# A vision tower on one core: q and k of the second attention phase in three chunks of 128 columns in place of four of 96

## The chip, the cores and the metric

The kernel runs on one core of a Trainium2 chip. The metric is the device time of one execution in microseconds (us). Durations in the rows come from one profiled execution.

## What is computed

64 images of 3 x 224 x 224 become 196 patches each; with a class token that is 64 sequences of 197 rows of 192 features. Two layers follow. The change lies in the attention of the second:

```python
h = tokens(x)                                # 64 x 197 x 192
h = h + attention0(layernorm(h))             # with rotary embedding
h = h + experts0(layernorm(h))               # top-1 of 4 experts, 192 -> 768 -> 192
h = h + attention1(layernorm(h))
h = h + ffn1(layernorm(h))                   # 192 -> 768 -> 192

def attention1(x):                           # 12 heads of 16, causal, no rotary embedding
    q, k, v = x @ wq.T, x @ wk.T, x @ wv.T
    score = causal(q @ k.T * 16 ** -0.5)     # for each head
    return (softmax(score) @ v) @ wo.T
```

All of it is float32.

## The kernel before

The program runs five phases one after the other: attention with the patch embedding (`a0`), routing (`r`), experts (`e`), the second attention (`a1`) and the second feed-forward layer (`f1`). One function, `attention_phase`, writes both attentions; `rope` in it is true for the first and false for the second, and the profile gives both the same names and lines.

The second attention works on 32 pairs of images, 394 rows (`G`) to a pair. A pair passes through stages in consecutive steps of one loop that is written out by hand: tiles of 128 rows are normalized and transposed (`E`), q, k and v are projected (`PR`), row maxima of the scores are found (`M`), probabilities and outputs are formed (`O`), and the result is projected and stored (`Y`). In each step every engine goes through its own list, in the order in which it is written, for up to five pairs at once. On TensorE the list has 16 calls `both(u)`, each a group of scores with the keys on partitions for pair `o` into `ps_c` and a group with the queries on partitions for pair `m` into `ps_b`; the other work stands between them:

```python
both(0)
project_qk(i, 0)
both(1)
project_qk(i, 1)
both(2)
embedding(tile_at(s, 0))
both(3)
project_qk(i, 2)
both(4)
project_qk(i, 3)
both(5)
transpose_maxima(o, 1)
weigh_values(v, 1)
```

(`embedding` does nothing in the second phase.) Precision: an operand of the projections is split into a high and a low part, and `project_qk` (line 770) sums five products into one PSUM tile, `ps_work`, for one chunk `c` of 96 of the 384 columns of q and k. The scores use three bfloat16 parts of q and k. For each chunk ScalarE copies the high part out of `ps_work` (`first_part_of`, line 470) and VectorE subtracts it into `rest` (`rotate`, line 624); the next chunk waits for that. Over two chunks at a time ScalarE forms the middle part (`second_part`, line 476) and GpSimd the last (`third_part`, line 394). So j = 0 stands for q, chunks 0 and 1, and j = 1 for k, chunks 2 and 3.

The parts go to `QT` and `KT`, whose partitions hold 16 features of one part in each of six slots, over a scratch in DRAM. SyncE's queue (SP) issues that in the order of its list: `write` (line 300), one transfer for each j and part, and `stack` (line 310), one for each of six slots for q and six for k. A read waits for the writes of its own j and part; the scores of `both(2)` in the next step wait for all twelve reads (`stacked`). The same list holds the loads of tiles, the loads of the residual and the stores. VectorE's list has one maximum (line 642) for each `both`, which frees a bank of `ps_b`, two banks in turn, and between them the subtractions, the statistics of the tiles and the divisions (`a_ON`, line 656).

Of the kernel before, what the change touches and what calls it, by code (L numbers as in the profile page):

```python
# [117 lines left out]
def attention_phase(nc, name, x_dram, h_in, h_out, scratch, w, tables, embed, experts=None):  # L118

    with ExitStack() as ctx:  # L120
# [10 lines left out]
            return ctx.enter_context(nc.psum_tensor(f"{name}_{n}", shape, dt))  # L131

        rope = tables["rope"] is not None

        ident = sb("ident", [P, P])
        ident_b = sb("ident_b", [P, P], BF16)
# [22 lines left out]
        neg_half = sb("neg_half", [P, 1])  # L159
        xn = [sb(f"xn{u}", [P, D + DB]) for u in range(2)]  # L160
        xs = sb("xs", [P, 3, RING * G])
        rest = sb("rest", [KC, 4, G])
        parts = sb("parts", [KC, 4, 3, G], BF16)
        QT = [sb(f"QT{u}", [P, HEADS, G], BF16) for u in range(RING)]
        KT = [sb(f"KT{u}", [P, HEADS, G], BF16) for u in range(RING)]
        V = [sb(f"V{u}", [P, 2, 2, HEADS, 2 * DH]) for u in range(RING)]
# [82 lines left out]
        def _(sp):  # L249
# [40 lines left out]
            def write(i, j, part):  # L290
                if i is None:
                    return
                if part == HI:
                    sp.wait_ge(hi_done, (2 * i + j + 1) if rope else (4 * i + 2 * j + 2))
                elif part == MID:
                    sp.wait_ge(mid_done, 2 * i + j + 1)
                else:
                    sp.wait_ge(lo_done, 2 * i + j + 1)
                at_least(sp, stacked[i % RING], STACK * (i // RING))
                sp.dma_start(scratch[i % RING, j, part].rearrange("e d h t -> (d h) e t"), parts[:, 2 * j:2 * j + 2, part])\  # L300
                    .then_inc(written[j][part], 16)

            def stack(i, j, part):
                if i is None:
                    return
                sp.wait_ge(written[j][part], 16 * (i + 1))
                dst = (QT, KT)[j][i % RING]
                for slot, wanted in enumerate((Q_SLOTS, K_SLOTS)[j]):
                    if wanted == part:
                        sp.dma_start(dst[slot * DH:(slot + 1) * DH], scratch[i % RING, j, part].rearrange("e d h t -> (e d) h t"))\  # L310
                            .then_inc(stacked[i % RING], 16)

            for n in range(TILE_BUFS - 1):
                load(n)
# [33 lines left out]
        def _(pool):  # L348
# [41 lines left out]
            def third_part(i, j):  # L390
                if i is not None:
                    pool.wait_ge(mid_done, 2 * i + j + 1)
                    at_least(pool, written[j][LO], 16 * i)
                    nc.gpsimd.tensor_tensor(parts[:, 2 * j:2 * j + 2, LO], rest[:, 2 * j:2 * j + 2],  # L394
                                            parts[:, 2 * j:2 * j + 2, MID], ALU.subtract).then_inc(lo_done, 1)

            def maxima(i, g):
                if i is None:
# [39 lines left out]
        def _(act):  # L438
# [17 lines left out]
            def first_part(i, j):  # L456
                if i is None:
                    return
                if rope:
                    at_least(act, written[j][HI], 16 * i)  # L460
                    act.wait_ge(qk_done, 4 * i + 2 * j + 2)
                    nc.scalar.copy(parts[:, 2 * j:2 * j + 2, HI], qk[:, 2 * j:2 * j + 2]).then_inc(hi_done, 1)

            def first_part_of(i, c):
                if i is None or rope:
                    return
                if c % 2 == 0:
                    at_least(act, written[c // 2][HI], 16 * i)
                act.wait_ge(qk_ps, 4 * i + c + 1)
                nc.scalar.copy(parts[:, c, HI], ps_work[0:KC, 0:G]).then_inc(hi_done, 1)  # L470

            def second_part(i, j):
                if i is not None:
                    act.wait_ge(rest_done, (2 * i + j + 1) if rope else (4 * i + 2 * j + 2))
                    at_least(act, written[j][MID], 16 * i)
                    nc.scalar.copy(parts[:, 2 * j:2 * j + 2, MID], rest[:, 2 * j:2 * j + 2]).then_inc(mid_done, 1)  # L476

            def maxima(i, g):
                if i is not None:
# [80 lines left out]
        def _(dve):  # L560
# [48 lines left out]
                last.then_inc(xs_lo, 1)  # L609

            def rotate(i, c):
                if i is None:
                    return
                dve.wait_ge(qk_ps, 4 * i + c + 1)
                if rope:
                    if c % 2 == 0:
                        at_least(dve, qk_done, 4 * (i - 1) + 2 * (c // 2) + 2)
                    nc.vector.tensor_tensor(rq[:, c].rearrange("p e (g t) -> p e g t", g=2),
                                            ps_work[0:KC, None, 0:G].rearrange("p e (g t) -> p e g t", g=2).broadcast_to([KC, 2, 2, TOK]),
                                            turn[:, :, None, :].broadcast_to([KC, 2, 2, TOK]), ALU.mult).then_inc(rope_done, 1)  # L620
                else:
                    dve.wait_ge(hi_done, 4 * i + c + 1)
                    at_least(dve, lo_done, 2 * (i - 1) + c // 2 + 1)
                    nc.vector.tensor_tensor(rest[:, c], ps_work[0:KC, 0:G], parts[:, c, HI], ALU.subtract).then_inc(rest_done, 1)  # L624

            def without_first(i, j):
                if i is not None and rope:
# [83 lines left out]
        def _(pe):  # L711
# [37 lines left out]
            def transpose_tile(n, i):  # L749
                if n is None:  # L750
                    return
                pe.wait_ge(xn_done, n + 1)
                at_least(pe, xs_lo, n)
                if i is not None:
                    pe.wait_ge(rope_done if rope else rest_done, 4 * (i + 1))
                r = rows(n)
                for c in range(2):
                    last = nc.tensor.transpose(ps_work[:, c * P:c * P + r], xn[n % 2][0:r, c * P:(c + 1) * P], ident[0:r, 0:r])
                last.then_inc(xt_ps, 1)

            def project_qk(i, c):
                if i is None:
                    return
                if c == 0:
                    pe.wait_ge(xs_lo, pair_end(i))
                else:
                    pe.wait_ge(rope_done if rope else rest_done, 4 * i + c)
                at = i % RING * G
                for n, (ws, x) in enumerate(PRODUCTS):
                    last = mm(ps_work[0:KC, 0:G], wqk[:, ws, c * KC:(c + 1) * KC].bitcast(F32R), xs[:, x, at:at + G].bitcast(F32R),  # L770
                              start=(n == 0), stop=(n == len(PRODUCTS) - 1))
                last.then_inc(qk_ps, 1)

# [889 lines left out]
def build(nc, t, out):  # L1663

    def dram(name, shape):
        return nc.dram_tensor(name, shape, F32, kind="Internal").ap()

    h_embed, h_attn0, h_experts, h_attn1 = (dram(n, [IMG * TOK, D]) for n in ("h_embed", "h_attn0", "h_experts", "h_attn1"))
    scratch = nc.dram_tensor("scratch", [RING, 2, 3, 2, DH // 2, HEADS, G], BF16, kind="Internal").ap()
    rows = EXPERTS * capacity() + SPARE_TILES * TS  # L1670
    sorted_x, sorted_y = dram("sorted_x", [rows, D]), dram("sorted_y", [n_tiles() * TS, D])
    tables0 = {"ident": t["ident"], "rope": t["rope"]}
    tables1 = {**t, "rope": None}
    with ExitStack() as ctx:
        passed = [ctx.enter_context(nc.semaphore(f"passed_{e}")) for e in ("sp", "pool", "dve", "pe")]
        with nc.cleanup_on_exit():
            attention_phase(nc, "a0", t["patches"], h_embed, h_attn0, scratch, {"tok": t["w_tok"], "qkv": t["wqkv0"], "o": t["wo0"]},
                            tables0, True)
        index_all = ctx.enter_context(nc.sbuf_tensor("index_all", [P, 4 * -(-TILES // 4)], I32))
        table = ctx.enter_context(nc.sbuf_tensor("table", [1, 2, n_tiles()], I32))  # L1680
        with ExitStack() as weights:
            resident = {k: weights.enter_context(nc.sbuf_tensor(f"experts_{k}", shape, F32)) for k, shape in (
                ("w1", [P, EXPERTS, 2, HIDDEN]), ("b1", [P, EXPERTS, HC]), ("w2", [P, EXPERTS, HC * D]), ("b2", [P, EXPERTS, D]))}
            route_phase(nc, "r", passed, h_attn0, sorted_x, (index_all, table), tables1, 
                        {"wg": t["wg"], "bg": t["bg"], "w1": t["w1_0"], "b1": t["b1_0"],
                         "w2": t["w2_0"].rearrange("p e c n -> p e (c n)"), "b2": t["b2_0"]}, resident)
            expert_phase(nc, "e", passed, sorted_x, sorted_y, table, tables1, resident)
        attention_phase(nc, "a1", h_attn0, h_experts, h_attn1, scratch, {"qkv": t["wqkv1"], "o": t["wo1"]}, tables1, False,
                        (sorted_y, index_all))
        ffn_phase(nc, "f1", passed, h_attn1, out,  # L1690
                  {"w1": t["w1_1"], "b1": t["b1_1"], "w2": t["w2_1"], "b2": t["b2_1"], "alpha_e": t["alpha_e"], "alpha_r": t["alpha_r"]},
                  tables1)
# [86 lines left out]
```

## Time and profile before

| | |
|---|---|
| median of 3 runs | 3394.2 us (3388.61 to 3395.06) |
| profiled execution | 3394.47 us, its span 3392.6 us |
| busy in the span | TensorE 87%, VectorE 57%, ScalarE 39%, GpSimd 28% |
| granted TensorE clock, mean | 0.93 |

The span runs from the first instruction to the last. PE is TensorE's matmuls, PEld its weight loads, DVE VectorE, ACT ScalarE, POOL GpSimd, SP SyncE. Times in the rows count from the start of the span. The granted clock is the share of full speed that the chip gave TensorE.

### The profile page before, as it was taken

To read this page: it belongs to the slowest core of one execution; us is meant where nothing else is said; L and a number is where in the kernel's file an instruction comes from. 1 tells how busy PE (TensorE), PEld (TensorE's weight loads), DVE (VectorE), ACT (ScalarE), POOL (GpSimd) and SP (SyncE) were. 2 spreads that over 40 slices of the span, in tenths; PEclk is the share of its full clock that TensorE was granted. 3 is DMA by queue.
4 is the path that set the end of the run, shared out by engine and by line. 5 is a ranking of instruction groups with operands and counts; after the bars stand their busy time and mean duration, and the time that the engine had idled before them with its cause. 6 is when DMAs were issued, how large, how long until landed. Compare 5 with 4: busy or idle time off the path is not lost. (4 is left out here: it accounts for less than half of the span.)

```text
span 3392.6 us, 73793 instructions
## 1 busy us (share of the span) xinstructions
PE 2938.4 (87%) x27030; PEld 2593.1 (76%) x27030; DVE 1925.0 (57%) x4983; ACT 1325.6 (39%) x2996; POOL 936.7 (28%) x1645
## 2 busy tenths in 40 slices
PE   4889989899899968499999388888888888779999
PEld 3777778787777767499999367777777677679999
DVE  3667667676676657533333266666666666344443
ACT  1344434444344411133333144444445444423333
POOL 4333233233332237400000433333333333100010
PEclk8899999999999965599999679999999999989999
DMA  4666656656666443212121266675666676311111
GB/s 124 137 156 143 151 140 149 156 139 150 148 145 149 96 161 110 89 51 59 57 58 56 64 132 140 143 142 125 143 145 135 131 148 134 87 39 49 49 52 38
DMA packets 323505, 383.31 MB, mean 113 GB/s; under 512 B 57346, under 2 KB 293282, under 8 KB 310914
## 3 DMA queue, kind: packets, MB, share of 16 engines
q1 hardware_dynamic: 308738, 358.08, 45.5%
q0 software_dynamic: 9472, 19.38, 2.2%
q8 instruction: 189, 3.10, 0.4%
q10 hardware_dynamic: 4992, 1.82, 0.3%
q14 instruction: 114, 0.93, 0.1%
HBM read 247.55 MB, written 129.76 MB: 111 GB/s over the span
## 5 line engine op out<-in xcount | busy, mean ns | idle before, releaser
L642 DVE TENSOR_REDUCE a_mx<-a_ps_b 128x2 f32<-128x394 f32 (+1 forms) x1024 | 569.9, 562 | 315.3 <-PE a_ps_b L730 305.5
L452 ACT ACTIVATE a_probs<-a_ps_c 128x394 f32<-128x394 f32 (+1 forms) x1024 | 511.7, 505 | 425.5 <-PE a_ps_c L730 421.9
L770 PE MATMUL a_ps_work<-a_xs,a_wqk 128*96 128x394 f32 x1280 | 308.0, 373 | 119.5 <-DVE a_xs L607 45.2
L725 PE MATMUL a_ps_b<-a_KT,a_QT 96*128 96x197 bf16 (+1 forms) x3072 | 362.6, 228 | 17.8 <-DVE a_mx L642 9.5
L725 PE MATMUL a_ps_c<-a_QT,a_KT 99*128 99x197 bf16 (+1 forms) x3072 | 365.3, 229 | 2.9 <-DMA a_QT<-a_mT 1.5
L770 PEld LDWEIGHTS a_ps_work<-a_xs,a_wqk 128*96 128x96 f32 x1280 | 198.7, 171 | 195.7 <-DVE a_rest L624 71.4
L730 PE MATMUL a_ps_b<-a_mask_q,a_ident_b 128*128 128x256 bf16 (+1 forms) x1024 | 306.1, 299 | 0.0
L730 PE MATMUL a_ps_c<-a_mask_k,a_ident_b 128*128 128x256 bf16 (+1 forms) x1024 | 304.9, 298 | 0.0
L725 PEld LDWEIGHTS a_ps_b<-a_KT,a_QT 96*128 96x128 bf16 (+1 forms) x3072 | 248.2, 110 | 58.5 <-DVE a_mx L642 18.5
L725 PEld LDWEIGHTS a_ps_c<-a_QT,a_KT 99*128 99x128 bf16 (+1 forms) x3072 | 215.6, 109 | 85.0 <-issue 48.9
L394 POOL TENSOR_TENSOR a_parts<-a_rest,a_parts 96x788 bf16<-96x788 f32 x128 | 201.5, 1574 | 222.0 <-ACT a_parts L476 221.7
L746 PE MATMUL a_ps_front<-a_w_tok,a_patches 128*128 128x192 f32 x1188 | 217.4, 334 | 28.6 <-DVE a_wv L571 24.7
L1585 ACT ACTIVATE e_hid<-e_ps_up,e_b 128x384 f32<-128x384 f32 x222 | 129.1, 582 | 273.8 <-PE e_ps_up L1640 230.4
L403 POOL TENSOR_SCALAR a_nm<-a_mx 128x24 f32<-128x24 f32 x128 | 38.7, 302 | 698.6 <-DVE a_mx L642 698.6
L1657 PE MATMUL e_ps_y<-e_w,e_hid 128*128 128x192 f32 x1332 | 226.4, 329 | 1.3 <-ACT e_hid L1585 0.7
L1657 PEld LDWEIGHTS e_ps_y<-e_w,e_hid 128*128 128x128 f32 x1332 | 215.4, 190 | 10.1 <-ACT e_hid L1585 10.1
L746 PEld LDWEIGHTS a_ps_front<-a_w_tok,a_patches 128*128 128x128 f32 x1188 | 198.0, 196 | 30.4 <-issue 30.3
L1044 ACT ACTIVATE f_hid<-f_ps_up,f_b 128x384 f32<-128x384 f32 x198 | 115.3, 582 | 248.1 <-PE f_ps_up L1151 248.1
L1640 PE MATMUL e_ps_up<-e_xT,e_w 128*128 128x384 f32 x1110 | 205.6, 343 | 6.7 <-DVE e_xT L1616 6.7
L1170 PE MATMUL f_ps_y<-f_w,f_hid 128*128 128x192 f32 x1188 | 201.9, 329 | 1.2 <-ACT f_hid L1044 0.7
L1640 PEld LDWEIGHTS e_ps_up<-e_xT,e_w 128*128 128x128 f32 x1110 | 194.6, 190 | 7.1 <-DVE e_xT L1616 7.1
L1170 PEld LDWEIGHTS f_ps_y<-f_w,f_hid 128*128 128x128 f32 x1188 | 192.1, 190 | 9.2 <-ACT f_hid L1044 9.2
(182 smaller groups left out, 5569.3 us busy)
## 6 DMA issues: line engine op xcount, KB each, us to landing
scratch<-a_parts SPq DMA_DIRECT2D x384, 147.8 KB, 4.7
a_QT<-scratch SPq DMA_DIRECT2D x384, 147.8 KB, 4.7
a_KT<-scratch SPq DMA_DIRECT2D x384, 147.8 KB, 4.1
a_patches<-in_patches SPq DMA_DIRECT2D x99, 480.0 KB, 5.0
h_attn<-a_y SPq DMA_DIRECT2D x128, 96.0 KB
e_x<-sorted_x SPq DMA_DIRECT2D x37, 288.0 KB, 2.8
sorted_y<-e_y SPq DMA_DIRECT2D x37, 288.0 KB, 2.2
f_h<-h_attn SPq DMA_DIRECT2D x33, 288.0 KB, 3.0
```

Source lines behind the costliest of these rows:

```text
L394: nc.gpsimd.tensor_tensor(parts[:, 2 * j:2 * j + 2, LO], rest[:, 2 * j:2 * j + 2], parts[:, 2 * j:2 * j + 2, MID], ALU.subtract).then_inc( ...
L452: nc.scalar.activation(dst[:, heads[0]:heads[0] + n], ps_c[k % 2][0:size, 0:n * width].rearrange("p (h q) -> p h q", h=n), ACT.Exp, scale= ...
L642: nc.vector.tensor_reduce(mx[0:size, g, t, heads[0]:heads[0] + n], ps_b[k % 2][0:size, 0:n * width].rearrange("p (h q) -> p h q", h=n), AX ...
L725: mm(bank[0:l1 - l0, n * width:(n + 1) * width], left[0:depth, hd, at + l0:at + l1], right[0:depth, hd, at + r0:at + r1], start=(n == 0), ...
L730: return mm(out, ident_b[0:l1 - l0, 0:l1 - l0], rhs, start=False, stop=True, skip_group_check=True)
L746: last = mm(ps_front[:, 0:D], patches[u][:, c * P:(c + 1) * P], w_tok[:, c], start=(c == 0), stop=(c == PC - 1))
L770: last = mm(ps_work[0:KC, 0:G], wqk[:, ws, c * KC:(c + 1) * KC].bitcast(F32R), xs[:, x, at:at + G].bitcast(F32R), start=(n == 0), stop=(n ...
L1044: nc.scalar.activation(hid[p % 2][:, m], ps_up[m % UP_BANKS][:, 0:TS], ACT.Gelu_apprx_tanh, bias=b1[:, m:m + 1]).then_inc(gelu_done, 1)
L1170: last = mm(ps_y[:, k // 2, (k % 2) * D:(k % 2 + 1) * D], hid[p % 2][:, m, k * P:(k + 1) * P], w2[:, m], start=(m == 0), stop=(m == HC - 1))
L1585: nc.scalar.activation(hid[p][:, m], ps_up[m % UP_BANKS][:, 0:TS], ACT.Gelu, bias=b1[p][:, m:m + 1])\
L1640: last = mm(ps_up[m % UP_BANKS][:, 0:TS], w1[p][:, ws, m * P:(m + 1) * P].bitcast(F32R), xT[p][:, xs].bitcast(F32R), start=(n == 0), stop= ...
L1657: last = mm(ps_y[:, k // 2, (k % 2) * D:(k % 2 + 1) * D], hid[p][:, m, k * P:(k + 1) * P], w2[p][:, m], start=(m == 0), stop=(m == HC - 1))
```

## The change

In the second attention `project_qk` makes three chunks of 128 columns. The columns are ordered anew on the host: a chunk holds 8 heads, for each of the 16 features of a head those 8. Chunks 0 and 1 (all of q and a third of k) form the first group, chunk 2 the second. The tiles `rest` and `parts` have 128 partitions and three chunks. The high part and the rest are made three times a step; the middle and last parts are made for two chunks and then for one. The scratch has a tensor of its own for this phase, with q and k in one dimension; a part is written by chunk, in one transfer each, and the reads of k wait for both groups' writes. The first attention keeps its shapes.

```diff
+        CHUNKS, CH = (4, KC) if rope else (3, P)
+        group_end = (2, CHUNKS)
+        WRITES = (16, 16) if rope else (32, 16)
...
-        rest = sb("rest", [KC, 4, G])
-        parts = sb("parts", [KC, 4, 3, G], BF16)
+        rest = sb("rest", [CH, CHUNKS, G])
+        parts = sb("parts", [CH, CHUNKS, 3, G], BF16)
...
-                sp.dma_start(scratch[i % RING, j, part].rearrange("e d h t -> (d h) e t"), parts[:, 2 * j:2 * j + 2, part])\
-                    .then_inc(written[j][part], 16)
+                if rope:
+                    sp.dma_start(scratch[i % RING, j, part].rearrange("e d h t -> (d h) e t"), parts[:, 2 * j:2 * j + 2, part])\
+                        .then_inc(written[j][part], 16)
+                    return
+                for c in range(2 * j, group_end[j]):
+                    sp.dma_start(scratch[i % RING, part, :, 8 * c:8 * (c + 1)], parts[:, c, part]).then_inc(written[j][part], 16)
...
-                sp.wait_ge(written[j][part], 16 * (i + 1))
+                for group in (j,) if rope else range(j + 1):
+                    sp.wait_ge(written[group][part], WRITES[group] * (i + 1))
                 dst = (QT, KT)[j][i % RING]
+                rows = (scratch[i % RING, j, part].rearrange("e d h t -> (e d) h t") if rope else
+                        scratch[i % RING, part, :, HEADS * j:HEADS * (j + 1)])
...
-                    nc.gpsimd.tensor_tensor(parts[:, 2 * j:2 * j + 2, LO], rest[:, 2 * j:2 * j + 2],
-                                            parts[:, 2 * j:2 * j + 2, MID], ALU.subtract).then_inc(lo_done, 1)
+                    group = slice(2 * j, group_end[j])
+                    nc.gpsimd.tensor_tensor(parts[:, group, LO], rest[:, group], parts[:, group, MID], ALU.subtract)\
+                        .then_inc(lo_done, 1)
...
-                if i is None or rope:
+                if i is None or c >= CHUNKS or rope:
                     return
...
-                nc.scalar.copy(parts[:, c, HI], ps_work[0:KC, 0:G]).then_inc(hi_done, 1)
+                nc.scalar.copy(parts[:, c, HI], ps_work[0:CH, 0:G]).then_inc(hi_done, 1)
...
-                    nc.scalar.copy(parts[:, 2 * j:2 * j + 2, MID], rest[:, 2 * j:2 * j + 2]).then_inc(mid_done, 1)
+                    nc.scalar.copy(parts[:, 2 * j:group_end[j], MID], rest[:, 2 * j:group_end[j]]).then_inc(mid_done, 1)
...
-                    nc.vector.tensor_tensor(rest[:, c], ps_work[0:KC, 0:G], parts[:, c, HI], ALU.subtract).then_inc(rest_done, 1)
+                    nc.vector.tensor_tensor(rest[:, c], ps_work[0:CH, 0:G], parts[:, c, HI], ALU.subtract).then_inc(rest_done, 1)
...
-                    last = mm(ps_work[0:KC, 0:G], wqk[:, ws, c * KC:(c + 1) * KC].bitcast(F32R), xs[:, x, at:at + G].bitcast(F32R),
+                    last = mm(ps_work[0:CH, 0:G], wqk[:, ws, c * CH:(c + 1) * CH].bitcast(F32R), xs[:, x, at:at + G].bitcast(F32R),
...
+    scratch1 = nc.dram_tensor("scratch1", [RING, 3, DH, 2 * HEADS, G], BF16, kind="Internal").ap()
...
+            order = np.arange(2 * D).reshape(3, P // DH, DH).transpose(0, 2, 1).reshape(-1)
+            qk = np.concatenate([q.T, k.T], axis=1)[:, order]
```

The counts that waits compare with (4 chunks a pair before, 3 now; 16 a write group before, 32 and 16 now) follow.

## Rows read from the trace of the kernel before

**Rows 1.** The page, busy us and share of the span, by engine.
```profile
PE 2938.4 (87%) x27030; PEld 2593.1 (76%) x27030; DVE 1925.0 (57%) x4983; ACT 1325.6 (39%) x2996; POOL 936.7 (28%) x1645
```

**Rows 2.** Windows: stretch, length, busy PE, PEld, DVE, ACT, POOL, clock, DMA, GB/s.
```profile
1927.69:2899.00 971.31, 841.84 (x9246) 686.28 (x9247) 615.97 (x1573) 462.47 (x1149) 346.23 (x648) 0.94 0.66 136
...
2387.92:2419.29 31.37, 28.09 (x311) 23.07 (x311) 19.88 (x52) 15.24 (x38) 11.11 (x21) 0.95 0.73 154
2419.29:2449.37 30.08, 26.48 (x311) 21.77 (x311) 19.83 (x52) 15.14 (x38) 11.11 (x21) 1.00 0.64 136
```

**Rows 3.** Waits of PE, 2005 to 2889 us: us in total, times, longest.
```profile
PE a_ps_work L770 <- DVE a_rest L624: 36.0, 55, 0.9
PE a_ps_o L844 <- DVE a_ON L656: 32.9, 29, 1.9
```

**Rows 4.** Timeline of PE: start us, us, engine, line, what, [idle before <-releaser].
```profile
2424.07 1.14 PE L770 MATMUL a_ps_work<-a_xs,a_wqk 128*96 128x394 f32 x5
2425.05 0.35 PE L725 MATMUL a_ps_c<-a_QT,a_KT 99*128 99x197 bf16 x2
...
2426.49 1.13 PE L770 MATMUL a_ps_work<-a_xs,a_wqk 128*96 128x394 f32 x5 [0.70 <-DVE a_rest L624]
2427.46 0.34 PE L725 MATMUL a_ps_c<-a_QT,a_KT 99*128 99x197 bf16 x2
...
2427.76 0.34 PE L725 MATMUL a_ps_b<-a_KT,a_QT 96*128 96x197 bf16 x2
...
2452.76 0.34 PE L725 MATMUL a_ps_c<-a_QT,a_KT 99*128 99x197 bf16 x2
...
2453.34 0.34 PE L725 MATMUL a_ps_c<-a_QT,a_KT 99*128 99x197 bf16 x2
```

**Rows 5.** Timeline of PE, the first pair's third and fourth chunk.
```profile
1934.09 1.95 PE L770 MATMUL a_ps_work<-a_xs,a_wqk 128*96 128x394 f32 x5 [1.24 <-DVE a_rest L624]
1937.28 1.96 PE L770 MATMUL a_ps_work<-a_xs,a_wqk 128*96 128x394 f32 x5 [1.24 <-DVE a_rest L624]
```

**Rows 6.** Weight loads of lines 770 and 1151: ns min/median/max, first and last start.
```profile
L770 PEld LDWEIGHTS a_ps_work<-a_xs,a_wqk x195: 159/161/165, 2360.3 to 2641.5; 128*96 128x96 f32 x195
...
L1151 PEld LDWEIGHTS f_ps_up<-f_xT,f_w1s x750: 187/188/192, 3004.3 to 3297.2; 128*128 128x128 f32 x188
```

**Rows 7.** The chain that ended last, matmuls of line 1151: start us, us.
```profile
3016.67 5.21 PE f_ps_up L1151 x30
```

**Rows 8.** Groups by line, 2000 to 2900 us: count | busy, mean ns | idle before.
```profile
L394 POOL TENSOR_TENSOR a_parts<-a_rest,a_parts 96x788 bf16<-96x788 f32 x59 | 92.8, 1572 | 93.4 <-ACT a_parts L476 93.4
...
L624 DVE TENSOR_TENSOR a_rest<-a_ps_work,a_parts 96x394 f32<-96x394 f32 x116 | 65.5, 565 | 117.8 <-PE a_ps_work L770 112.6 <-ACT a_parts L470 3.9
...
L470 ACT CAST a_parts<-a_ps_work 96x394 bf16<-96x394 f32 x116 | 56.0, 483 | 171.6 <-PE a_ps_work L770 171.6
```

**Rows 9.** Timeline of DVE, maxima around the third chunk.
```profile
2425.28 0.53 DVE L642 TENSOR_REDUCE a_mx<-a_ps_b 128x2 f32<-128x394 f32 x1
...
2426.36 0.56 DVE L642 TENSOR_REDUCE a_mx<-a_ps_b 128x2 f32<-128x394 f32 x1
```

**Rows 10.** Lines 310 and 300 on SP, 2360 to 2660 us: issue ns, then landing.
```profile
DMA to landing us min/median/max: 3.1/4.3/6.3
...
L300 SPq DMA_DIRECT2D scratch<-a_parts x60: 317/367/1425, 2361.9 to 2654.3; - x60
...
DMA to landing us min/median/max: 2.5/4.5/6.3
```

**Rows 11.** Timeline of SP's queue, a middle part's write and the last reads.
```profile
2430.54 0.32 SPq L300 DMA_DIRECT2D scratch<-a_parts  x1
...
2443.62 2.43 SPq L310 DMA_DIRECT2D a_KT<-scratch  x3
```

More of the change, by code:

```diff
@@ L293, in write @@
                 if part == HI:
-                    sp.wait_ge(hi_done, (2 * i + j + 1) if rope else (4 * i + 2 * j + 2))
+                    sp.wait_ge(hi_done, (2 * i + j + 1) if rope else (CHUNKS * i + group_end[j]))
                 elif part == MID:
@@ L305, in stack @@
                     return
-                sp.wait_ge(written[j][part], 16 * (i + 1))
+                for group in (j,) if rope else range(j + 1):
+                    sp.wait_ge(written[group][part], WRITES[group] * (i + 1))
                 dst = (QT, KT)[j][i % RING]
+                rows = (scratch[i % RING, j, part].rearrange("e d h t -> (e d) h t") if rope else
+                        scratch[i % RING, part, :, HEADS * j:HEADS * (j + 1)])
                 for slot, wanted in enumerate((Q_SLOTS, K_SLOTS)[j]):
                     if wanted == part:
-                        sp.dma_start(dst[slot * DH:(slot + 1) * DH], scratch[i % RING, j, part].rearrange("e d h t -> (e d) h t"))\
-                            .then_inc(stacked[i % RING], 16)
+                        sp.dma_start(dst[slot * DH:(slot + 1) * DH], rows).then_inc(stacked[i % RING], 16)
             for n in range(TILE_BUFS - 1):
@@ L392, in third_part @@
                     pool.wait_ge(mid_done, 2 * i + j + 1)
-                    at_least(pool, written[j][LO], 16 * i)
-                    nc.gpsimd.tensor_tensor(parts[:, 2 * j:2 * j + 2, LO], rest[:, 2 * j:2 * j + 2],
-                                            parts[:, 2 * j:2 * j + 2, MID], ALU.subtract).then_inc(lo_done, 1)
+                    at_least(pool, written[j][LO], WRITES[j] * i)
+                    group = slice(2 * j, group_end[j])
+                    nc.gpsimd.tensor_tensor(parts[:, group, LO], rest[:, group], parts[:, group, MID], ALU.subtract)\
+                        .then_inc(lo_done, 1)
             def maxima(i, g):
@@ L459, in first_part @@
                 if rope:
-                    at_least(act, written[j][HI], 16 * i)
+                    at_least(act, written[j][HI], WRITES[j] * i)
                     act.wait_ge(qk_done, 4 * i + 2 * j + 2)
@@ L464, in first_part_of @@
             def first_part_of(i, c):
-                if i is None or rope:
+                if i is None or c >= CHUNKS or rope:
                     return
                 if c % 2 == 0:
-                    at_least(act, written[c // 2][HI], 16 * i)
-                act.wait_ge(qk_ps, 4 * i + c + 1)
-                nc.scalar.copy(parts[:, c, HI], ps_work[0:KC, 0:G]).then_inc(hi_done, 1)
+                    at_least(act, written[c // 2][HI], WRITES[c // 2] * i)
+                act.wait_ge(qk_ps, CHUNKS * i + c + 1)
+                nc.scalar.copy(parts[:, c, HI], ps_work[0:CH, 0:G]).then_inc(hi_done, 1)
             def second_part(i, j):
                 if i is not None:
-                    act.wait_ge(rest_done, (2 * i + j + 1) if rope else (4 * i + 2 * j + 2))
-                    at_least(act, written[j][MID], 16 * i)
-                    nc.scalar.copy(parts[:, 2 * j:2 * j + 2, MID], rest[:, 2 * j:2 * j + 2]).then_inc(mid_done, 1)
+                    act.wait_ge(rest_done, (2 * i + j + 1) if rope else (CHUNKS * i + group_end[j]))
+                    at_least(act, written[j][MID], WRITES[j] * i)
+                    nc.scalar.copy(parts[:, 2 * j:group_end[j], MID], rest[:, 2 * j:group_end[j]]).then_inc(mid_done, 1)
             def maxima(i, g):
@@ L611, in rotate @@
             def rotate(i, c):
-                if i is None:
+                if i is None or c >= CHUNKS:
                     return
-                dve.wait_ge(qk_ps, 4 * i + c + 1)
+                dve.wait_ge(qk_ps, CHUNKS * i + c + 1)
                 if rope:
@@ L621, in rotate @@
                 else:
-                    dve.wait_ge(hi_done, 4 * i + c + 1)
+                    dve.wait_ge(hi_done, CHUNKS * i + c + 1)
                     at_least(dve, lo_done, 2 * (i - 1) + c // 2 + 1)
-                    nc.vector.tensor_tensor(rest[:, c], ps_work[0:KC, 0:G], parts[:, c, HI], ALU.subtract).then_inc(rest_done, 1)
+                    nc.vector.tensor_tensor(rest[:, c], ps_work[0:CH, 0:G], parts[:, c, HI], ALU.subtract).then_inc(rest_done, 1)
             def without_first(i, j):
@@ L754, in transpose_tile @@
                 if i is not None:
-                    pe.wait_ge(rope_done if rope else rest_done, 4 * (i + 1))
+                    pe.wait_ge(rope_done if rope else rest_done, CHUNKS * (i + 1))
                 r = rows(n)
@@ L761, in project_qk @@
             def project_qk(i, c):
-                if i is None:
+                if i is None or c >= CHUNKS:
                     return
@@ L766, in project_qk @@
                 else:
-                    pe.wait_ge(rope_done if rope else rest_done, 4 * i + c)
+                    pe.wait_ge(rope_done if rope else rest_done, CHUNKS * i + c)
                 at = i % RING * G
                 for n, (ws, x) in enumerate(PRODUCTS):
-                    last = mm(ps_work[0:KC, 0:G], wqk[:, ws, c * KC:(c + 1) * KC].bitcast(F32R), xs[:, x, at:at + G].bitcast(F32R),
+                    last = mm(ps_work[0:CH, 0:G], wqk[:, ws, c * CH:(c + 1) * CH].bitcast(F32R), xs[:, x, at:at + G].bitcast(F32R),
                               start=(n == 0), stop=(n == len(PRODUCTS) - 1))
@@ L1687, in build @@
             expert_phase(nc, "e", passed, sorted_x, sorted_y, table, tables1, resident)
-        attention_phase(nc, "a1", h_attn0, h_experts, h_attn1, scratch, {"qkv": t["wqkv1"], "o": t["wo1"]}, tables1, False,
+        attention_phase(nc, "a1", h_attn0, h_experts, h_attn1, scratch1, {"qkv": t["wqkv1"], "o": t["wo1"]}, tables1, False,
                         (sorted_y, index_all))
@@ L1739, in stacked, with projections @@
         return np.ascontiguousarray(np.stack([w[:P], np.concatenate([w[P:], w[P:]])], axis=1))
-    def projections(q, k, v):
-        order = np.concatenate(qk_features())
-        return stacked(np.concatenate([q.T[:, order], k.T[:, order], v.T], axis=1))
+    def projections(q, k, v, pairwise):
+        if pairwise:
+            order = np.concatenate(qk_features())
+            qk = np.concatenate([q.T[:, order], k.T[:, order]], axis=1)
+        else:
+            order = np.arange(2 * D).reshape(3, P // DH, DH).transpose(0, 2, 1).reshape(-1)
+            qk = np.concatenate([q.T, k.T], axis=1)[:, order]
+        return stacked(np.concatenate([qk, v.T], axis=1))
     def every_partition(v):
@@ L1760 @@
         "patches": patches, "w_tok": chunks(x["L0_tok_W"].T, P),
-        "wqkv0": projections(x["L0_attn_W_q"], x["L0_attn_W_k"], x["L0_attn_W_v"]), "wo0": chunks(x["L0_attn_W_o"].T, KC),
-        "wqkv1": projections(x["L1_attn_wq"], x["L1_attn_wk"], x["L1_attn_wv"]), "wo1": chunks(x["L1_attn_wo"].T, KC),
+        "wqkv0": projections(x["L0_attn_W_q"], x["L0_attn_W_k"], x["L0_attn_W_v"], True), "wo0": chunks(x["L0_attn_W_o"].T, KC),
+        "wqkv1": projections(x["L1_attn_wq"], x["L1_attn_wk"], x["L1_attn_wv"], False), "wo1": chunks(x["L1_attn_wo"].T, KC),
         "w1_0": np.stack([stacked(x["L0_ffn_W1"][e]) for e in range(EXPERTS)], axis=1),
```

## The prediction

> **What bounds the kernel now.** I began with the busy line of the page: TensorE is the busiest engine [rows 1]. The change touches one phase alone, so I went to the stretches next. The second attention phase projects its 32 pairs of images between 1927.69 and about 2899 us; there TensorE is busy 842 of 971 us, VectorE 616, ScalarE 462, GpSimd 346 [rows 2]. Two neighbouring steps follow under it: a step (one pair through the loop) is 30.08 us where the granted clock is 1.00 and 31.37 us where it is 0.95 [rows 2]. TensorE runs its list in the order written, so a step is TensorE's work plus the places where it stands still for someone. The view of waits names them: 36.0 us in 55 waits for VectorE's `a_rest` at line 770, against 32.9 us for `a_ON` at line 844 [rows 3]. The first is the projection of q and k: all its chunks go through one PSUM tile, `ps_work`, so chunk c+1 starts only when ScalarE has taken the high part of chunk c and VectorE the rest.
>
> The timeline of one step shows what a chunk costs [rows 4]. The third chunk starts at 2424.07, and the scores behind it (`both(4)`) at 2425.05: its five matmuls hold TensorE 0.98 us. One `both` is 0.58 us long (2452.76 to 2453.34). `both(4)` is therefore over at 2425.05 + 0.58 = 2425.63; the fourth chunk starts at 2426.49, after a wait of which the row gives 0.70 us; `both(5)` starts at 2427.46.
>
> **The change part by part.** *The fourth chunk goes, with its wait.* After the third chunk and `both(4)`, TensorE goes straight to `both(5)`: 2425.63 in place of 2427.46, so 1.83 us less a step (0.97 of matmuls, 0.86 of standing still). The first pair has no scores to put between its chunks: there the third starts at 1934.09 and the fourth at 1937.28, 3.19 us apart [rows 5], and this is what it saves. Sum: 31 x 1.83 + 3.19 = 59.9 us.
>
> *The three chunks that stay get wider weights, 128 columns for 96.* The moving side is unchanged: 394 columns for each of five products. What a chunk then costs I read from the last phase, whose matmuls of the same type have 128 x 128 weights [rows 6]: a load takes 188 ns against 161 here, and yet 30 such matmuls with 384 moving columns pass in 5.21 us [rows 7], 174 ns apiece, less than one load. So the loads lie beside the matmuls; 174 x 394/384 = 178 ns, which is no more than the 0.98/5 = 196 ns of a chunk now. Lower bound of the cost: nothing. What may show is the first load of a chunk, behind which nothing runs yet: 27 ns x 3 x 32 = 2.6 us. The upper bound is that every load is waited for: 27 ns x 15 x 32 = 13 us. I take the 2.6, since the row with 128 columns is the same operation and shows no more.
>
> The Trainium skill (TensorE: Matmul & The Clock Gate, section LDWEIGHTS) says that a weight load takes a time proportional to its columns. By it four chunks of 96 and three of 128 load for equally long, 384 columns a product, and a chain of matmuls paced by its loads would gain nothing from the change but the wait; the rival below works that out. The rows show that load time does rise, but by 17% for a third more columns, and hidden.
>
> *The splits.* ScalarE's copy of a chunk (483 ns) and VectorE's subtraction (565 ns) fall from four a step to three; the second group is one chunk, so its middle part on ScalarE and its last part on GpSimd (1572 ns for two chunks) are about half as long [rows 8]. The three left run on 128 partitions for 96, with the same 394 elements on each; I count no difference, as the time of the two-chunk GpSimd operation against its element count a partition, 1572/788, is what a partition costs. Bounds for GpSimd: nothing to a third more, 0.5 us a step, which lies in its idle time. None of this is on TensorE's path except the wait already counted: those engines are idle a third of the time or more. Does the next work stand ready 1.83 us sooner? The scores of `both(5)` on `a_ps_b` need the maximum of two banks before: that one starts at 2425.28 and takes 0.53, so it is done at 2425.81 [rows 9]. They started at 2427.76 [rows 4], and would now at 2425.93: ready by 0.12 us. The maximum behind the third chunk's subtraction starts at 2426.36 and is done at 2426.92 [rows 9], well ahead of the following scores, which stand behind the transposed maxima and the weighted values. From there on every chain (middle part, outputs, statistics of the next tiles) starts at something that TensorE itself finishes, so it moves with it.
>
> *The writes and reads of the scratch.* Each of the three parts goes out in three transfers of one chunk where it went in two of two chunks: nine for six a step, the same bytes; the twelve reads stay. The three more issues stand on SP's queue at 0.37 us each (the median at line 300), 1.1 us a step [rows 10]. Behind them in the same queue wait the reads, the next tile's load, and the stores. The one that matters is the last read: `both(2)` of the next step wants it. It is issued in the group that starts at 2443.62 and takes 2.43, so it is out by 2446.05 [rows 11], and lands 4.3 us later (median of line 310 [rows 10]), 2450.35. `both(2)` starts at 2452.76 [rows 4]: 2.4 us to spare. The chain of writes begins with the middle part, issued at 2430.54 [rows 11], behind the maxima that move with TensorE, so what the step loses it loses too. Of the 2.4 us the three issues take 1.1; 1.3 are left. With the longest landing there, 6.3, it would miss by 0.7 now and then. Cost taken: nothing; covered by this margin.
>
> *The granted clock.* One step of the two shown is 1.29 us longer at 0.95 [rows 2]. Steps of another length meet those drops otherwise, and I know no way to say how. If half of 28 steady steps pay now, none would save 18 us more and all would cost 18 us. I take zero.
>
> Sum: 59.9 - 2.6 = 57.3 us off. The profiled execution took 3394.5 us in all (span 3392.6), and the median is 3394.2, so both stand for the same: 3394.2 - 57.3 = 3337.
>
> **The rivals.**
> *Loads set the pace (chance 0.08).* If each matmul had to wait for its load, a load rose by a third as the columns do, from 161 to 215 ns, and the 35 ns between load and pace (196 - 161) stayed, five matmuls would take 1.25 us in place of 0.98. Three chunks then lose 0.81 us of the 1.83, and 1.02 are left: 31 x 1.02 + 2.4 for the first pair = 34, so 3360. Against it are the 188 ns [rows 6] and the 174 ns [rows 7].
>
> *VectorE takes over behind the third chunk (0.10).* The margin of 0.12 us at `both(5)` is thin. If the maximum comes later, the scores wait, and with them the maxima's transposes; half the gain gone gives 3394 - 29 = 3365. For it: the maximum stands behind the statistics of a tile. Against: what runs on VectorE before that maximum is unmoved, and behind it a subtraction of 565 ns is gone.
>
> *No gain (0.05).* The wait for the scratch takes exactly what the chunk gave: the chain of transfers grows by 2.4 + 1.83 = 4.2 us, 3394.
>
> *Slower by the scratch (0.06).* Beyond 4.2 us the step gets longer. It happens if one more landing comes in series, because the reads of k's parts now wait for both groups' writes: 1.1 us of issues and 4.5 us of a landing (median of line 300 [rows 10]) make 5.6, a wait of 5.6 - 2.4 = 3.2 a step, 1.4 more than is saved: 30 x 1.4 = 42, 3436. Against it: the first group's writes are issued long before the second's, and stand ahead of them in the same queue.
>
> **How the numbers follow.** My forecast, 3337, has 0.71, with its own range 3316 to 3358 (clock 18 to each side, 3 below for no cost of the loads). The two partial gains (3360 and 3365) lie on the upper side with 0.18 together. The range 3314 to 3366 holds the forecast and both; the 0.11 above are left out, and some on each side for what I did not see. A measurement of this kernel tells 0.2%, about 7 us, from no change. Faster: 0.71 + 0.18 = 0.89; same 0.05; slower 0.06.
>
> **What would show it.** After: line 770's matmuls from 640 to 480 in the phase, 196 ns apart or less, with loads near 188; steady steps near 28.25 us at a clock of 1.00; waits for `a_rest` at this line down from 36 us to about half; the wait for `a_ON` as before; no wait of `a_ps_b` for a transfer of `scratch`. I would be wrong by the clock if full-clock steps are 28.25 us and the sum is not; by the loads if matmuls of a chunk stand 215 ns apart; by the scratch if `both(2)` waits for a DMA; by VectorE if `both(5)` waits for `a_mx`.

## The result, and the profile after

| | before | changed |
|---|---|---|
| median | 3394.6 us (3388.6 to 3395.6, 4 runs) | 3331.6 us (3330.0 to 3333.5, 4 runs) |
| profiled execution, span | 3392.6 us | 3328.2 us |

The ratio is 0.9818, 95% interval 0.9801 to 0.9835: 63 us, or 1.8%, less. The forecast was 3337, with a range of 3314 to 3366.

The lines that answer to those of before follow; the new line numbers are some ten higher. First the page: TensorE is still the busiest, and lost 50 us of work [rows 1].

```profile
PE 2888.8 (87%) x26870; PEld 2569.7 (77%) x26870; DVE 1905.5 (57%) x4951; ACT 1302.9 (39%) x2964; POOL 914.7 (27%) x1645
```

Windows of the changed kernel: two steps next to each other, and the 28 steps from the fourth pair's first chunk to the last pair's (columns as in [rows 2]).

```profile
2381.64:2410.03 28.39, 25.45 (x305) 21.43 (x305) 19.30 (x51) 14.46 (x37) 10.42 (x21) 1.00 0.76 151
2410.03:2438.43 28.40, 25.43 (x306) 21.45 (x306) 19.30 (x51) 14.46 (x37) 10.44 (x21) 1.00 0.74 149
...
2003.52:2817.94 814.42, 727.26 (x8545) 611.61 (x8545) 544.26 (x1413) 406.23 (x1037) 293.48 (x592) 0.97 0.72 148
```

The same 28 steps of the kernel before:

```profile
2013.67:2882.38 868.71, 766.52 (x8684) 628.47 (x8684) 559.55 (x1441) 426.03 (x1065) 312.64 (x592) 0.97 0.67 138
```

A full-clock step went from 30.08 [rows 2] to 28.37 us (28.35 to 28.40 in most steps), 1.71 us less. Both of the two steps shown now run at a clock of 1.00, where one of two ran at 0.95 before. The 28 steps together lost 868.71 - 814.42 = 54.3 us. Of that 28 x 1.71 = 47.9 is the shorter step; the other 6.4 are steps that are no longer lengthened: 14 of the 28 were 0.8 us or more over the full-clock length before, 7 are after.

The waits of PE from 2003 us to 2825: us in total, times, longest.

```profile
PE a_ps_o L854 <- DVE a_ON L666: 31.6, 28, 1.1
...
PE a_ps_work L780 <- DVE a_rest L634: 16.7, 27, 1.0
...
PE a_ps_b L735 <- DMA a_KT<-scratch: 0.4, 1, 0.4
```

The wait for the rest of a chunk is less than half of what it was, the wait for `a_ON` is as before [rows 3], and in the 28 steps the scratch makes TensorE wait once. It does so once more at each end of the phase, where fewer pairs are in work: in the second pair's step (the kernel before, 1927 to 2013 us, then the changed one, 1924 to 2003) and in the step behind the last pair's (2883 to 2960 us, then 2818 to 2895):

```profile
PE a_ps_b L725 <- DMA a_KT<-scratch: 2.7, 1, 2.7
PE a_ps_b L735 <- DMA a_KT<-scratch: 4.9, 1, 4.9
```
```profile
PE a_ps_b L725 <- DMA a_KT<-scratch: 2.7, 1, 2.7
PE a_ps_b L735 <- DMA a_KT<-scratch: 3.9, 1, 3.9
```

The timeline of PE shows the third chunk with `both(4)` and `both(5)` close behind it, where the fourth chunk and its wait stood [rows 4]; the last two lines are the two groups of `both(2)` in the next step.

```profile
2414.90 1.17 PE L780 MATMUL a_ps_work<-a_xs,a_wqk 128*128 128x394 f32 x5
2415.91 0.34 PE L735 MATMUL a_ps_c<-a_QT,a_KT 99*128 99x197 bf16 x2
...
2416.49 0.34 PE L735 MATMUL a_ps_c<-a_QT,a_KT 99*128 99x197 bf16 x2
...
2416.78 0.34 PE L735 MATMUL a_ps_b<-a_KT,a_QT 96*128 96x197 bf16 x2
...
2441.87 0.35 PE L735 MATMUL a_ps_c<-a_QT,a_KT 99*128 99x197 bf16 x2
...
2442.17 0.33 PE L735 MATMUL a_ps_b<-a_KT,a_QT 96*128 96x197 bf16 x2
```

Weight loads of the wider chunks (ns min/median/max) and the splits (mean ns after the bar), answering [rows 6] and [rows 8]:

```profile
L780 PEld LDWEIGHTS a_ps_work<-a_xs,a_wqk x120: 186/188/193, 2381.6 to 2588.4; 128*128 128x128 f32 x120
```
```profile
L404 POOL TENSOR_TENSOR a_parts<-a_rest,a_parts 128x394 bf16<-128x394 f32 (+1 forms) x56 | 68.4, 1222 | 34.2 <-ACT a_parts L486 34.2
...
L634 DVE TENSOR_TENSOR a_rest<-a_ps_work,a_parts 128x394 f32<-128x394 f32 x84 | 47.8, 569 | 78.4 <-PE a_ps_work L780 70.9 <-ACT a_parts L480 3.5 <-issue 1.6
...
L480 ACT CAST a_parts<-a_ps_work 128x394 bf16<-128x394 f32 x84 | 40.9, 487 | 128.9 <-PE a_ps_work L780 128.9
```

The loads take 188 ns, as in the last phase, and ScalarE's copy and VectorE's subtraction on 128 partitions cost what they did on 96 [rows 8]. GpSimd's 1222 ns is the mean of two shapes: by itself the operation on two chunks takes 1573, as before, and the one on a single chunk 870.

VectorE's maximum ahead of `both(5)`, from the timeline of DVE, and SP's writes and last reads, from its timeline and from the view of line 308 (issue in ns, then landing):

```profile
2416.12 0.53 DVE L652 TENSOR_REDUCE a_mx<-a_ps_b 128x2 f32<-128x394 f32 x1
```
```profile
2419.55 1.16 SPq L308 DMA_DIRECT2D scratch<-a_parts  x2
...
2435.90 1.23 SPq L320 DMA_DIRECT2D a_KT<-scratch  x3
```
```profile
L308 SPq DMA_DIRECT2D scratch<-a_parts x77: 517/539/1650, 2362.8 to 2596.6; - x77
...
DMA to landing us min/median/max: 2.2/4.3/6.8
```

The maximum is done at 2416.65, 0.13 us before the scores at 2416.78 that need it. A write takes SP 0.54 us where it took 0.37 [rows 10].

The last reads are out by 2437.13; with 4.3 us to land (the median there too) that is 2441.43. What waits for them is the second group of `both(2)`, on `ps_b`, for the pair just projected; its first group, on `ps_c`, belongs to another pair. The second group starts at 2442.17, so this sum leaves 0.74 us, where the same sum for the kernel before leaves 2453.06 - 2450.35 = 2.7. (The prediction and the expectations below count to the first group: 2.4 and 0.4.) The sum is also on the low side, since the landing time counts from the start of an issue and not from its end. For the reads of 2378.3 to 2379.6 the trace has the landing itself, 4.0 us at most, so by 2383.6; the scores that want them start at 2385.43, 1.8 us later and without a wait.

### The profile page after: what moved, and what is told of

Read it like the earlier page. It is cut to its first block and busy times, and to the rows that moved or that the text cites. A ratio compares the mean times of both kernels' runs of the same rounds, so it can differ in the third digit from the quotient of the medians.

```text
span 3328.2 us, 73569 instructions
## 1 busy us (share of the span) xinstructions
PE 2888.8 (87%) x26870; PEld 2569.7 (77%) x26870; DVE 1905.5 (57%) x4951; ACT 1302.9 (39%) x2964; POOL 914.7 (27%) x1645
## 5 line engine op out<-in xcount | busy, mean ns | idle before, releaser
L780 PE MATMUL a_ps_work<-a_xs,a_wqk 128*96 128x394 f32 (+1 forms) x1120 | 269.6, 372 | 101.9 <-DVE a_xs L617 49.0
L780 PEld LDWEIGHTS a_ps_work<-a_xs,a_wqk 128*96 128x96 f32 (+1 forms) x1120 | 184.4, 182 | 160.7 <-DVE a_xs L617 66.0
L404 POOL TENSOR_TENSOR a_parts<-a_rest,a_parts 96x788 bf16<-96x788 f32 (+2 forms) x128 | 179.1, 1399 | 160.9 <-ACT a_parts L486 160.9
## 6 DMA issues: line engine op xcount, KB each, us to landing
a_QT<-scratch SPq DMA_DIRECT2D x384, 147.8 KB, 4.5
a_KT<-scratch SPq DMA_DIRECT2D x384, 147.8 KB, 4.1
scratch<-a_parts SPq DMA_DIRECT2D x192, 147.8 KB, 4.6
scratch<-a_parts SPq DMA_DIRECT2D x288, 98.5 KB, 4.2
```

What stands on the lines that cost most here:

```text
L404: nc.gpsimd.tensor_tensor(parts[:, group, LO], rest[:, group], parts[:, group, MID], ALU.subtract)\
L780: last = mm(ps_work[0:CH, 0:G], wqk[:, ws, c * CH:(c + 1) * CH].bitcast(F32R), xs[:, x, at:at + G].bitcast(F32R), start=(n == 0), stop=(n ...
```

## Experiments

The first four ran on one chip against the kernel before, then 3389.8 us; the next four on another, where it took 3395.7. Step lengths are those at a granted clock of 1.00. The code shows the lists of the second attention; the branches that leave the first attention as it was are left out.

### A fourth chunk's matmuls without its wait

```diff
-                for n, (ws, x) in enumerate(PRODUCTS):
+                for n, (ws, x) in [(n, p) for _ in range(1 if rope or c < 2 else 2) for n, p in enumerate(PRODUCTS)]:
```

> The changed kernel, but the five products of the third chunk are computed twice into the same tile before it is read: a fourth chunk's matmuls come back, its wait does not. Theory (the gain is 0.97 us of matmuls and 0.86 us of waiting a step, both on TensorE's path): the full-clock step goes from 28.37 to 29.35 us, 32 x 0.98 = 31 us more, 3363. Rival (the matmuls were hidden and the wait alone was paid): within 5 us of 3332. Of the clock: the number of steps that are about 1.3 us longer may change with the length of the step, up to 20 us either way.

3365.6 us, 0.9936 (0.9917 to 0.9954) of the kernel before. The windows show two steps of it; the timeline of PE shows the ten matmuls of the third chunk.

```profile
2459.13:2488.38 29.25, 26.29 (x311) 22.33 (x311) 19.28 (x51) 14.46 (x37) 10.41 (x21) 1.00 0.67 143
2488.38:2517.65 29.27, 26.31 (x310) 22.33 (x310) 19.28 (x51) 14.46 (x37) 10.43 (x21) 1.00 0.70 147
```
```profile
2463.99 2.06 PE L780 MATMUL a_ps_work<-a_xs,a_wqk 128*128 128x394 f32 x10
```

The step grows by 0.89 us. The matmuls are on the path; five more behind five cost a little less than a chunk of their own, which takes 1.01 us (2414.90 to 2415.91), probably because nothing covers a chunk's first load. The rival, hidden matmuls, is out. The 28 steps took 846.6 us, 32.2 more than in the changed kernel: 28 x 0.89 = 24.9 is the longer step, and the rest stands in steps at a lower clock, 15 that were 0.8 us or more over the full-clock length where the changed kernel has 7.

### The wait without the matmuls

```diff
                 project_qk(i, 3)
+                if i is not None and not rope:
+                    pe.wait_ge(rest_done, CHUNKS * (i + 1))
```

(behind `both(4)`, where the fourth chunk stood)

> The changed kernel, but TensorE waits ahead of the scores behind the third chunk's second neighbour until VectorE has subtracted that chunk: the wait comes back, the matmuls do not. In the changed kernel those scores start at 2416.49 and the subtraction ends at 2417.31, so the theory gives 0.86 to 0.9 us more a step, 28 us, 3360. Rival (the wait takes the place of another one later in the step): under 10 us more. Together with the run of the matmuls alone it should make up the 1.71 us a step between the kernels.

3359.5 us, 0.9917 (0.9899 to 0.9935). Windows, and the wait in PE's list of waits:

```profile
2426.11:2455.37 29.26, 25.58 (x305) 21.36 (x305) 19.28 (x51) 14.54 (x37) 10.43 (x21) 1.00 0.70 144
```
```profile
PE a_ps_c L735 <- DVE a_rest L634: 19.9, 28, 0.7
```

The step grows by 0.88 us. So the wait takes nothing from a later one. The two halves, 0.89 and 0.88, make 1.77; less the 0.1 that the wider loads cost in the three chunks (below) this is the 1.71 between the kernels within 0.05.

### The kernel before with its fourth chunk later

```diff
-                project_qk(i, 3)
                 both(5)
+                project_qk(i, 3)
```

(and the same on ScalarE and VectorE, second attention only)

> The kernel before, with four chunks of 96, but the fourth chunk stands one pair of score groups later on TensorE, ScalarE and VectorE (second attention only). Two groups of 0.58 us then lie between the third chunk and the fourth in place of one. Theory: chunks can follow each other 2.42 us apart at the least, 0.98 + 2 x 0.58 = 2.14, so 0.28 us of the 0.86 stay: 0.58 x 31 = 18 us less, 3377. Rival (what counts is the number of chunks, not where they stand): 3394.

3374.1 us, 0.9960 (0.9945 to 0.9974): 16 us less.

```profile
2434.62:2464.37 29.75, 26.70 (x310) 21.77 (x310) 20.06 (x52) 15.20 (x38) 11.15 (x21) 1.00 0.73 153
2464.37:2494.06 29.69, 26.64 (x310) 21.75 (x310) 20.03 (x52) 15.19 (x38) 11.13 (x21) 1.00 0.68 144
```

The step is 0.36 us shorter, where 0.58 was expected. The timeline of PE shows the chunks 2.42 us apart as before, with two score groups between them. The other 0.2 comes back later: ScalarE now copies the last chunk right ahead of the copies of the outputs, and from the maxima's transposes to the v projection TensorE takes 8.13 us for 7.94. The waits of the weight loads name those copies, 0.2 us in each of 28 steps; in the kernel before no wait for `a_OT` shows there.

```profile
PEld a_ps_o L838 <- ACT a_OT L502: 5.4, 28, 0.2
```

About a fifth of what the change gives a step was to be had by order alone.

### Each write in two transfers

```diff
-                    sp.dma_start(scratch[i % RING, part, :, 8 * c:8 * (c + 1)], parts[:, c, part]).then_inc(written[j][part], 16)
+                    for half in range(2):
+                        sp.dma_start(scratch[i % RING, part, 8 * half:8 * (half + 1), 8 * c:8 * (c + 1)],
+                                     parts[64 * half:64 * (half + 1), c, part]).then_inc(written[j][part], 16)
```

(the counts that waits compare with are doubled)

> The changed kernel, but each write of a chunk's part to the scratch goes out as two transfers of 64 partitions: 18 writes a step for 9, the same bytes. In the changed kernel a write takes 0.54 us of SP's queue (0.37 before), and the last reads land 0.4 us before TensorE wants them. Theory (the margin is nearly used up): two to four more microseconds of issues in the chain of writes and reads make TensorE wait for the scratch about 1 to 2.5 us a step, 30 to 75 us more, 3360 to 3405. Rival (transfers are hidden, the margin is still microseconds wide): within 5 us of 3332.

3357.6 us, 0.9914 (0.9895 to 0.9934): 26 us more than the changed kernel's 3331.6 on another chip, or 33 by the two ratios to the kernel before, 0.9914 and 0.9818. That is the lower end of what was expected. PE's waits for transfers from 2003 to 2830 us:

```profile
PE a_ps_c L737 <- DMA a_QT<-a_mT: 5.5, 15, 0.9
...
PE a_ps_b L737 <- DMA a_KT<-scratch: 4.2, 8, 1.3
```

The margin is thin, as the theory says, but the waits are 9.7 us, not 30. The 28 steps took 829.2 us, 14.7 more than in the changed kernel; 17 of them were 0.8 us or more over 28.37, where 7 were. More than half of the waits stand in those same steps, so what the waits cost and what the lower clock cost is not separated. In the second pair's step the wait for the scratch is 6.5 us, where six writes gave 2.7 and nine 4.9. And the larger wait of the 28 steps is one that was not expected: for the row maxima, a small transfer on ScalarE's queue.

### The changed kernel again

> The changed kernel again, on the chip of the next three. Every theory: 63 us under the kernel before, steady full-clock steps of 28.37 us.

3331.4 us, 0.9810 (0.9794 to 0.9827): as expected.

### Chunks farther apart

```diff
                 both(0)
-                project_qk(i, 0)
                 both(1)
-                project_qk(i, 1)
+                project_qk(i, 0)
                 both(2)
...
                 both(3)
-                project_qk(i, 2)
+                project_qk(i, 1)
                 both(4)
...
                 both(5)
+                project_qk(i, 2)
```

(likewise on ScalarE and VectorE, second attention only)

> The changed kernel with its three chunks farther apart in the second attention: behind both(1), both(3) and both(5) in place of both(0), both(1) and both(3), on TensorE, ScalarE and VectorE. By the waits alone a step loses 0.58 us in front of the first chunk and 0.58 in front of the second: 1.16 x 31 = 36 us less, 3296. But both(2), which wants the last reads of the scratch, now comes before the second chunk, so the time from the middle part's write to it shrinks by some 2.4 us, and 0.4 us is all that the changed kernel has to spare. Theory of the thin margin: TensorE waits about 2 us a step for the scratch and the gain is lost, 3330 to 3360. Rival (the transfers have microseconds left): 3296.

3315.3 us, 0.9768 (0.9752 to 0.9784). Windows of a step with a wait for the scratch and of one nearly without, and PE's waits for it:

```profile
2407.43:2435.51 28.08, 25.57 (x305) 21.34 (x306) 19.65 (x51) 14.57 (x37) 10.46 (x21) 1.00 0.75 154
2491.05:2518.55 27.50, 25.66 (x306) 21.36 (x306) 19.60 (x51) 14.49 (x37) 10.45 (x21) 1.00 0.73 153
```
```profile
PE a_ps_b L738 <- DMA a_KT<-scratch: 14.3, 21, 1.6
```

Between the two expectations. The margin is gone, as the theory said; but the wait is 0.7 us in 21 of the steps, not 2, and half of the gain is left. A margin of 0.74 us or more, as counted above to the group that waits, fits this better than the 0.4 of the expectation.

### All writes ahead of the waiting reads

```diff
+                write(i, 1, MID)
                 stack(i, 0, MID)
+                write(i, 1, LO)
                 stack(i, 1, HI)
-                write(i, 1, MID)
                 stack(i, 0, LO)
-                write(i, 1, LO)
```

> The changed kernel with SP's list in another order, second attention only: the writes of the second group's middle and last part stand ahead of reads that wait for an earlier write to land. The last reads should be issued about 4 us sooner in the step. Theory: TensorE waits for none of them in most steps of the changed kernel, so the time stays within 6 us of 3332. Rival (the scratch already costs something in each step): 10 to 20 us less.

> Both edits together: chunks farther apart, and the writes ahead of the waiting reads. Theory (the margin that the order gives back carries the spacing): the 1.16 us a step come through but for some 0.2 that ScalarE's copy of the last chunk puts in front of the outputs, 30 to 36 us under the changed kernel, 3296 to 3302. Rival (the transfers are bound by bandwidth, not by the order of the queue): no better than the spacing alone.

Without the spacing 3343.1 us, 0.9854 (0.9838 to 0.9870); with it 3321.3, 0.9781 (0.9758 to 0.9803). Both theories missed. The order costs 12 us by itself; with the spacing it gains nothing over the spacing alone, 3315.3 us (the two intervals overlap, so a loss of 6 us is not shown). That outcome is the rival's of the second text, but its reason, bandwidth, was not tried apart from the order. PE's waits without the spacing, and a stretch of the timeline that shows why:

```profile
PE a_ps_c L742 <- DMA a_QT<-a_mT: 10.4, 10, 2.5
```
```profile
2437.56 1.23 SPq L320 DMA_DIRECT2D a_KT<-scratch  x3
2438.84 0.42 SPq L320 DMA_DIRECT2D a_QT<-scratch  x1
...
2439.26 0.76 ACTq L504 DMA_DIRECT2D a_QT<-a_mT  x1
2439.36 1.56 SPq L320 DMA_DIRECT2D a_KT<-scratch  x3
```
```profile
2446.90 0.34 PE L742 MATMUL a_ps_c<-a_QT,a_KT 99*128 99x197 bf16 x2 [0.76 <-DMA a_QT<-a_mT]
```

Seven reads of 147.8 KB now go out within 3.4 us, and the 13.9 KB of the maxima are issued among them: the scores that want them are held until 2446.90, 7.6 us after the issue at 2439.26. The reads themselves take longer to land, a median of 5.3 us for 4.3 (line 320, 2360 to 2600 us):

```profile
DMA to landing us min/median/max: 3.8/5.3/8.6
```

In the changed kernel the reads of k come in two groups, 7 us apart; the same scores start 6.7 us after the issue (2430.02 and 2436.75), and no such wait shows in the 28 steps. The Trainium skill (Trainium Kernel Development and Optimization, section Key Constraints) says that DMAs issued from SP, ACT and POOL all run on the same 16 DMA engines and interleave. The wait for the transfer on ScalarE's queue, beside SP's reads, agrees with that; no view of these runs shows the DMA engines one by one.

### Chunks farther apart, one write ahead

```diff
                 stack(i, 0, MID)
+                write(i, 1, MID)
                 stack(i, 1, HI)
-                write(i, 1, MID)
                 stack(i, 0, LO)
                 write(i, 1, LO)
```

(on top of the spacing)

> The changed kernel with the chunks farther apart and one write alone moved in SP's list: the second group's middle part goes ahead of the reads of its high part. With the chunks farther apart alone TensorE waited 14.3 us in 21 waits for the last reads of the scratch; with all the writes moved ahead those waits went, but 12.8 us of waits for the maxima's transfer on ScalarE's queue came. Theory (the reads of k in one dense run hold up that small transfer, and one write less ahead keeps them apart): both waits small, 10 to 15 us under the spacing alone, 3300 to 3306 where the kernel before takes 3395. Rival (any earlier write brings the other wait): as with the spacing alone or worse, 3313 to 3322.

3299.3 us (5 runs), 0.9734 (0.9720 to 0.9747) of the kernel before, then 3390.0: 91 us less, the best of all. Windows and waits:

```profile
2423.40:2450.86 27.46, 25.43 (x306) 21.37 (x306) 19.56 (x51) 14.58 (x37) 10.44 (x21) 1.00 0.75 161
```
```profile
PE a_ps_b L742 <- DMA a_KT<-scratch: 1.7, 2, 1.3
PE a_ps_c L742 <- DMA a_QT<-a_mT: 0.4, 1, 0.4
```

Of the two waits 2.1 us are left, and the step is 27.46 us, 0.91 under the changed kernel. The 1.16 of the spacing are short of 0.25, about as much as in the kernel before with its later chunk, and the waits of the weight loads name the same copies of the outputs (7.2 us in 28 waits):

```profile
PEld a_ps_o L852 <- ACT a_OT L516: 7.2, 28, 0.3
```

6 of 28 steps are 0.8 us or more over 27.46.

## Why the prediction was right, and where it was off

**The chunk and its wait.** 1.83 us a step, less 0.08 for the first loads, makes 1.75 forecast; 1.71 measured. (The 28.25 that the prediction gave for a step leaves out its own 0.08; the step is 28.37.) Both halves were shown apart, 0.89 and 0.88, and neither hides behind the other nor behind anything later.

**The first pairs and the last.** 3.19 + 2 x 1.75 = 6.7 us forecast for the first three steps; they took 85.98 us before (1927.69 to 2013.67) and 79.07 after (1924.45 to 2003.52): 6.9. The agreement is in part luck. The three steps went from 25.23, 31.17 and 29.59 us to 21.38, 30.69 and 26.99: the first and the third saved more than forecast, and the second 0.5, since its wait for the scratch grew by 2.2. The last pair's 1.75 did not come: from its first chunk to the end of the span there are 510.2 us before and 510.3 after. Its chunk does save 1.7 us, but behind it the wait for the scratch grew by 1.2, and the rest is gone before the span ends.

**The wider weights.** 188 ns a load, and a chunk of 1.01 us for 0.98 (2414.90 to 2415.91), so 0.03 for 0.027 forecast. Its matmuls are 202 ns apiece, a little over the 196 that the prediction set as a sign. The rival of loads that set the pace needed 1.25. By the rule of the Trainium skill (TensorE: Matmul & The Clock Gate, section LDWEIGHTS) that load time goes with the columns, 161 would by estimate have become 215: the trace shows 188, all but hidden.

**VectorE.** 0.12 us of margin at `both(5)` was forecast, 0.13 is there, and in the 28 steps PE's waits name no maximum. That rival is out, by a margin that an edit can use up.

**The scratch.** This step was off, though not in the sign. Nine writes were priced at 0.37 us, the time of the old ones; in the new shape, 128 rows into 16 x 8, a write takes 0.54. The six became nine and 2.2 us became 4.9, not 3.3. The margin shrank by about 2.0 us, where 1.1 were counted. What was left hid it in the 28 steps, so the cost taken, nothing, came true there: 0.4 us of waits. At the ends of the phase, where little work stands beside the chain, it did not: 2.2 us more of waiting in the second pair's step and 1.2 behind the last pair. The slower rival stayed far off: it needed 3.2 us of waiting in each step, and even the run with halves, with twice the writes, has 9.7 in all 28.

**The clock.** Taken as zero, it gave 6.4 us, well inside the 18 either way (with which the prediction's own range ends at 3355, not 3358). The sum of what the trace shows: 47.9 + 6.9 + 6.4 = 61.2 us from the first chunk to the last pair's; another 3.2 us of the spans' difference lie before the first chunk, in phases that are the same in both kernels. These 6.4 and 3.2 us are what the forecast of 57 lacked, and the last pair's 1.75 and the 0.04 a step go the other way. The 14 lengthened steps are read from one execution of the kernel before; a second trace of the changed kernel again has 7. What decides how many steps are lengthened stays open. It is not the length of the step alone: the run with the matmuls and the run with the wait have steps of the same 29.26 us, and 15 and 8 long ones.

## What to carry to other kernels

Where one engine sets the pace and pieces go through a single buffer, count a piece as its work plus the turn-around of the buffer; the second was as large as the first here, and order alone could take part of it. A chain of transfers that is hidden has a margin, and an edit that shortens the step uses it: price each new transfer in its new shape, count to the very instruction that waits, and read the margin again before the next edit. At a loop's first and last pass, where other work does not hide the chain, its length shows as a wait. Issuing transfers earlier was no gain by itself here: with a dense run of large ones came waits for a small one.

## What the runs showed of the hardware

A write of 98.5 KB took SP's queue longer to issue (0.54 us) than one of 147.8 KB (0.37): the sides' shapes differ, 128 rows against 16 x 8, where they were alike before. Halving it to 64 rows left 0.575 us for each half. Whether the shape is the cause was not tried. A 13.9 KB transfer on ScalarE's queue held its reader until 7.6 us after its issue when SP had issued seven large reads about it; with the reads of k in two groups its reader started 6.7 us after the issue without a wait.
